# A causal mask moved from GpSimd selections into a bf16 product in PSUM

## What was changed

On diagonal steps, the column scores' two products no longer close the accumulation; a third product adds causS, transposed, to the first 128 columns of both heads (0 where a key may be seen, a large negative number where not, through the bf16 identity). The two selections on GpSimd and their semaphore are gone, and the values product waits for the exponential alone.

```diff
-        mask_done = sem("mask_done")
...
-                    if n in DIAG:
-
-                        pool.wait_ge(exp_done, N + 1)
-                        w = step_width(n)
-                        for a in range(2):
-                            block_ = pT[:, N % 4, a * w:a * w + P]
-                            ins = nc.gpsimd.affine_select(out=block_, in_=block_, pattern=[[1, P]], compare_op=ALU.is_ge,
-                                                          fill=zero, base=0, channel_multiplier=-1)
-                        ins.then_inc(mask_done, 1)
-                    elif Gi in G_SCAT:
+                    if n not in DIAG and Gi in G_SCAT:
...
                 for a in range(2):
                     ins = mm(PS[:, 2 + N % 2, a * w:(a + 1) * w], Kz[Gi % 2][:, 2 * p + a, j * P:(j + 1) * P],
-                             Qx[Gi % 2][:, t1 - w:t1], start=(a == 0), stop=True, skip_group_check=True)
+                             Qx[Gi % 2][:, t1 - w:t1], start=(a == 0), stop=n not in DIAG, skip_group_check=True)
+                if n in DIAG:
+                    ins = mm(PS[:, 2 + N % 2, 0:2 * w].rearrange("p (h w) -> p h w", h=2)[:, :, 0:P], causS[:],
+                             identb[:].unsqueeze(1).broadcast_to([P, 2, P]), start=False, stop=True, skip_group_check=True)
                 ins.then_inc(st_ready, 1)
...
-                if n in DIAG:
-                    pe.wait_ge(mask_done, len(DIAG) * Gi + DIAG.index(n) + 1)
-                else:
-                    pe.wait_ge(exp_done, N + 1)
+                pe.wait_ge(exp_done, N + 1)
```

More of the change, by code:

```diff
@@ L554, in scatter_one, with heads @@
                     xn[:, H * HT + t, :], None, bounds_check=SLOTS - 1, oob_is_err=False).then_inc(scat, 16)
-            def heads(Gi, zero):
+            def heads(Gi):
                 for n in range(SLOT):
@@ L609, in _ @@
             nc.gpsimd.memset(vs[:, :, :, 1, :], 1.0).then_inc(v_ones, 1)
-            zero = pool.to_reg(0.0)
             for Gi in range(B * NG):
-                heads(Gi, zero)
+                heads(Gi)
                 if Gi % NG == NG - 1:
```

## The computation

```python
q = (x @ Wq + bq).reshape(Bv, Tv, N_HEAD, HEAD_DIM)
k = (x @ Wk + bk).reshape(Bv, Tv, N_HEAD, LATENT)
v = (x @ Wv + bv).reshape(Bv, Tv, N_HEAD, LATENT)
qc = jnp.einsum('bthd,dl->bthl', q, Wc)
att = jnp.einsum('bthl,bshl->bhts', qc, k) * SCALE
causal = jnp.tril(jnp.ones((Tv, Tv), dtype=bool))
att = jnp.where(causal[None, None], att, -jnp.inf)
att = jax.nn.softmax(att, axis=-1)
y = jnp.einsum('bhts,bshl->bthl', att, v).reshape(Bv, Tv, N_HEAD * LATENT)
return y @ Wo + bo
```

## Baseline

| What | Value |
|---|---|
| median of three runs | 1077.17 us |
| the profiled execution's own time | 1078.49 us |
| span of the profile | 1076.7 us |
| TensorE products, busy | 873.8 us, 81% |
| VectorE, busy | 567.6 us, 53% |
| ScalarE, busy | 406.9 us, 38% |
| GpSimd, busy | 399.4 us, 37% |
| GpSimd selections (256) | 67.7 us |
| column scores, TensorE (640 products) | 142.7 us |
| values products, TensorE (1280) | 307.7 us |
| TensorE busy of 50 us, mean of nine windows from 350 to 800 us | 46.02 us |
| VectorE, ScalarE, GpSimd busy in the same | 30.19, 26.77, 13.62 us |

### One profiled run, no edit

The page is one execution under the profiler, slowest core; times in us unless marked ns, Lnnn a source line. Parts: engine busy times, 40 slices in busy tenths (PEclk is TensorE's granted clock), DMA queues, the critical chain, the costliest instruction groups (busy, mean ns, idle before and its releaser), DMA issues.

```text
span 1076.7 us, 16412 instructions
## 1 busy us (share of the span) xinstructions
PE 873.8 (81%) x5041; PEld 720.3 (67%) x5041; DVE 567.6 (53%) x1624; ACT 406.9 (38%) x803; POOL 399.4 (37%) x583
## 2 busy tenths in 40 slices
PE   2358599992678998998999799899999845899993
PEld 1235477771246887987888488888888823687773
DVE  6743245444369665665752575566641362345444
ACT  2101132321314564554641454656566211233323
POOL 2677266654002222221210111354642046356651
PEclk9999699997789999999999899999999868899997
DMA  9510345553620011114101001112110100446536
GB/s 357 205 49 25 104 145 177 172 153 118 196 53 1 20 43 30 43 41 139 30 21 42 1 10 34 42 51 60 47 34 21 40 21 25 146 138 190 167 105 198
DMA packets 96245, 94.11 MB, mean 87 GB/s; under 512 B 15274, under 2 KB 83004, under 8 KB 95415
## 3 DMA queue, kind: packets, MB, share of 16 engines
q1 hardware_dynamic: 86966, 81.00, 25.1%
q0 software_dynamic: 9216, 12.33, 3.7%
HBM read 54.95 MB, written 37.03 MB: 85 GB/s over the span
## 4 chain that ended last, share of the span: by engine, by line
PE 52%; DVE 15%; POOL 10%; SPq 7%; DMA 7%; issue 7%; ACT 1%; POOLq 0%; DVEq 0%; ACTq 0%
PE PS L1375 15%; PE PS L1282 8%; POOL xbuf L552 7%; PE PS L1269 6%; SPq L499 6%; PE PS L1331 5%; PE PS L1270 5%; PE PS L1356 4%; PE PS L1406 3%; DVE mxp L1052 3%; DVE den L1096 2%; DMA rden<-den 2%; DVE xs L1034 2%; PE PS L1243 2%; POOL area_o L588 2%
## 5 line engine op out<-in xcount | busy, mean ns | idle before, releaser
L1375 PE MATMUL PS<-pT,area_v 128*128 128x256 f32 (+1 forms) x1280 | 307.7, 364 | 20.4 <-POOL pT L568 20.2
L1052 DVE TENSOR_REDUCE mxp<-PS 128x2 f32<-128x512 f32 (+1 forms) x320 | 197.7, 630 | 149.5 <-PE PS L1331 81.9
L752 ACT ACTIVATE pT<-PS 128x512 f32<-128x512 f32 (+1 forms) x320 | 176.7, 554 | 186.7 <-PE PS L1356 183.9
L1375 PEld LDWEIGHTS PS<-pT,area_v 128*128 128x128 f32 x1280 | 211.7, 192 | 36.8 <-issue 22.5
L602 POOL DMA_INDIRECT ybuf<-area_o,yidx x160 | 155.6, 973 | 128.5 <-DVE area_o L1008 89.5
L1331 PE MATMUL PS<-Kz,Qx 128*128 128x256 f32 (+1 forms) x640 | 169.0, 355 | 17.5 <-DVE mxp L1052 11.1
L552 POOL DMA_INDIRECT xbuf<-xn,sidx x128 | 125.4, 980 | 88.3 <-issue 62.0
L1356 PE MATMUL PS<-Qx,Kz 128*128 128x256 f32 (+1 forms) x640 | 142.7, 305 | 6.6 <-ACT pT L752 5.5
L1331 PEld LDWEIGHTS PS<-Kz,Qx 128*128 128x128 f32 x640 | 113.6, 196 | 39.0 <-DVE mxp L1052 19.6
L588 POOL TENSOR_TENSOR area_o<-area_o,rden 128x512 f32<-128x512 f32 x32 | 40.7, 1271 | 258.5 <-DMA rden<-den 258.5
L568 POOL TENSOR_SCALAR_AFFINE_SELECT pT<-pT 128x128 f32<-128x128 f32 x256 | 67.7, 299 | 178.9 <-ACT pT L752 178.6
(11 more groups left out here) (160 smaller groups left out, 859.2 us busy)
## 6 DMA issues: line engine op xcount, KB each, us to landing
area_v<-xbuf SPq DMA_DIRECT2D x32, 340.0 KB, 3.2
area_v<-in_L_ffn_wg_dram SPq DMA_DIRECT2D x32, 256.0 KB, 3.4
area_v<-in_L_ffn_wu_dram SPq DMA_DIRECT2D x32, 256.0 KB, 3.7
area_v<-in_L_ffn_wd_dram SPq DMA_DIRECT2D x64, 128.0 KB, 2.5
rden<-den SPq DMA_DIRECT2D x256, 32.0 KB, 1.8
yg<-ybuf SPq DMA_DIRECT2D x24, 256.0 KB, 4.3
qkbuf<-stage SPq DMA_DIRECT2D x24, 256.0 KB, 3.0
xbuf<-Kz SPq DMA_DIRECT2D x4, 1360.0 KB, 10.9
```

The lines of the kernel that those rows point to most:

```text
L752: nc.scalar.activation(pT[:, N % 4, 0:w], PS[:, 2 + N % 2, 0:w], ACT.Exp).then_inc(exp_done, 1)
L1052: nc.vector.tensor_reduce(mxp[:, i, c, 2 * hp:2 * hp + 2], PS[:, k % 2, 0:2 * w].rearrange("p (h w) -> p h w", h=2), AX.X, ALU.max).then_i ...
L1375: ins = mm(PS[:, pv_bank(U, a), (p + 1) * TC - w:(p + 1) * TC], value_and_ones(j, h), pT[:, N % 4, a * w:(a + 1) * w], start=(first and p ...
```

## Timing with the edit

Run time went down by 1.1%.

The kernel after takes 1065.47 us (median of four runs, 1063.64 to 1066.82) beside 1076.56 us before: a ratio of 0.9894, 95% interval 0.9875 to 0.9913, so 11.1 us faster. The forecast was 1075 us with 1067 to 1083 as its range. The profiled spans are 1061.8 and 1076.7 us.

The account below looks back on a forecast made before the run. The prediction took TensorE to bound the attention. About 17 us of added products less 19 us saved (20.2 us of GpSimd waits, 1 us coming back) took 2 us off 1077.2, giving 1075 us, range 1067 to 1083.

Parts of the forecast that it names:

- the bounding engine: In the attention, TensorE is busy nearly all the time, with VectorE and ScalarE under two thirds busy.
- the mechanism: On GpSimd, a normalisation product waiting for reciprocals by DMA delays two selections and so TensorE's values product: 20.2 us, 13 waits.
- both terms of the sum: In the attention on TensorE: about 17 us added by 128 mask products, 19 us saved from GpSimd waits.
- the price of the added products: On TensorE's 128 diagonal steps: 0.14 us per product, 0.12 us in narrow steps, about 17 us in all.
- the saving: TensorE's 20.2 us of GpSimd waits end; returning waits and waits hidden by longer steps cancel but for 1 us: 19 saved.
- The strongest way to the other side: Half the GpSimd waits become waits on VectorE's reciprocals and row maxima: 10 us saved, 18 added, 1085 us; slower overall 0.28.

## Review

### Why the prediction was wrong

The forecast was 1075 us (1067 to 1083), the kernel took 1065.47. The main cause: GpSimd's selections cost nothing but 13 waits of TensorE, in which a selection stood in program order behind a normalisation product that was itself waiting for a DMA. With selections and new products both left out, the attention (first column-score product to last values product) is 22.4 us shorter than before, and the 128 products that replaced the selections on TensorE cost 10.8 us of that; the balance, 11.7 us, is what the attention gained, and the kernel went from 1076.56 to 1065.47 us. The kernel after with its products left out ran in 1053.95 us. The kernel before with its selections kept and only the normalisation moved four steps later ran in 1054.45 us: the same gain without any product, which shows that the order on GpSimd, and not the selections, cost the time.

- Right: the bounding engine, the mechanism, and both terms of the sum by name. TensorE lost 20.2 us in 13 listed waits for GpSimd, they all went, and nothing else of the removed work lay on the path.
- Wrong, and the larger miss: the price of the added products, above all in the narrow steps (column scores with 128 columns for each head; wide ones have 256). The forecast took 0.14 us from the spacing of wide steps that hold the same product among the row scores, called it 0.12 us for the narrow steps, and came to about 17 us. Measured by leaving the products out it is 10.8 us, 0.084 us each. By the steps, from one column score to the next, the 64 narrow steps grow by 2.7 us in all (median 0.074 us), where the forecast has 7.7, the 64 wide ones by 6.7 us (median 0.125 us), where it has 9.0, and the steps without a new product by 1.4 us, in which two steps at half the granted clock (0.5, 1.2 GHz) weigh 1.6 us. In a narrow step part of the price comes back: the values products behind a narrow pair take 0.73 us without the new product and 0.68 us with it, as behind a wide pair. The forecast scaled the narrow half from wide neighbours; the trace before has narrow steps (447.67 to 448.99 us, 1.32 us against 1.33 for a wide one), but none with the product between narrow column scores and values products, so it could not be read there. Why some steps, wide ones too, grow by next to nothing stays open.
- Wrong, and smaller: the saving. The forecast took the listed 20.2 us and let 1 us of it come back. About 1.0 us did come back: in four steps of the last group TensorE starts late in the kernels without waits for GpSimd, behind exponentials that ScalarE makes after taking out the sums. But the list of waits is too short. A listed wait is counted from the recorded end of the product before it: where the list has 1.38 us, the starts of the two products lie 1.78 us apart, against 0.25 us without the wait, so 1.53 us were lost. Summed over the 13 places the distances shrink by 22.3 us. The Trainium skill, Perfetto Trace Analysis, section "Tensor Engine Instruction (MATMUL, LD_WEIGHTS)", says that the profiler works out the end of a TensorE instruction from its size and does not observe it; the 1.53 us behind a listed 1.38 us agree with that. And 1.5 us came with the clock: in the kernel before it was 0.5 from 694.9 to 698.3 us, beginning 1.4 us after the longest of the waits (2.87 us) had ended, and two steps there took 1.5 us longer than in the kernels without the wait, where it was 1.0. That the wait brought the clock down is not shown. A remainder of 0.4 us the other way gives the 22.4 us.
- Together the cost was 6.2 us too high (17 against 10.8) and the saving 3.4 us too low (19 against 22.4); these 9.6 us are what lies between the forecast gain of 2 us and the attention's 11.7.
- The strongest way to the other side was that half of the waits only change their name, VectorE holding TensorE up at the same places, for 1085 us. They did not: the waits for row maxima and exponentials were 7.5 and 5.5 us before and 6.8 and 5.0 us after. VectorE was busy 294.9 of 503 us before and 290.7 of 490 us after, so it had room.

### What to carry to other kernels

When the bounding engine waits for a small operation on another engine, look at what stands ahead of that operation in its engine's program order: here a later place for one waiting instruction, with no work moved, gave 22 us where moving the work gave 11. Price work added to a pipelined engine by the spacing of steps of the very shape that it will join, widen the range where the trace holds no such step (here the narrow ones), and measure a wait by the distance between two starts with and without it, not by the listed idle time alone.

### What the runs showed of the hardware

A step whose column scores have half the columns was hardly shorter: in the kernel without products the narrow step took 1.33 us and the wide one 1.34 us. The narrow pair itself was shorter, 0.17 us to the start of the values products against 0.24, but these then took 0.73 us against 0.68. The values products with half the columns did save: four of them took 0.36 us (445.02 to 445.38 us) against 0.68 us. What makes the two differ was not tried. And 256 selections of about 0.30 us each, 128 x 128 elements, on GpSimd beside VectorE's row maxima left no trace in them: the mean of a row maximum was 630 or 631 ns in the three kernels with the selections and in the three without.
